# Two stacked recurrences on eight cores: the output addition waits for the state's low part, and TensorE's slot is reordered

## The edit

TensorE's slot puts the second layer's low pass ahead of the first lot. GpSimd's addition of the outputs also waits until VectorE has made the low part of the second layer's state of the later of its two steps (none is made of the last step).

```diff
@@ TensorE
             for at, t, u, lots in slots():
                 if t is not None:
                     first_product(t)
-                input_products(lots[0])
                 if u is not None:
                     if u == 0:
                         pe.wait_ge(w_lo_made[1][W_REC], W_PIECES)
                     pe.wait_ge(hi_made[1], nth_state(1, u - 1))
                     product_lo(1, u, range(K), range(K))
+                input_products(lots[0])
+                if u is not None:
                     pe.wait_ge(lo_made[1], nth_state(1, u - 1))
                     product_hi(1, u, range(K), range(K)).then_inc(rec_done[1], 1)
                 input_products(lots[1])
@@ GpSimd
                 if u is not None and u % 2:
                     pool.wait_ge(h_made[1], u + 1)
                     pool.wait_ge(x1_made, (u + 1) // 2)
+                    if u < T - 1:
+
+                        pool.wait_ge(lo_made[1], nth_state(1, u))
                     first = (u - 1) % 4
                     nc.gpsimd.tensor_tensor(outs[:, u - 1:u + 1], x1[:, u - 1:u + 1], h[1][:, first:first + 2],
                                             ALU.add).then_inc(out_made, 1)
```

## The program it belongs to

```python
# x: (128, 128, 512), cond: (128, 512), all float32
def layer0(h, z, W, b, alpha):            # W: (512, 1024)
    def step(h, z_t):
        gate = sigmoid(h @ Wh.T + z_t @ Wz.T + b)
        h_new = tanh(h * (1 - alpha) + gate * z_t)
        return h_new, h_new
def layer1(x, h0, Wx, Wh, b):
    def step(h, xw_t):
        h = tanh(xw_t + h @ Wh)           # xw = x @ Wx + b
        return h, h
x = x + layer0(cond, x, ...)
x = x + layer1(x, cond, ...)
```

## Baseline

| | before |
|---|---|
| median of 3 runs | 384.7 us (384.52 to 385.45) |
| profiled execution, its own time | 383.89 us |
| profiled span, slowest core | 382.1 us |
| spans of the 8 cores | 377.5 to 382.1 us |
| PE busy | 333.2 us (87%) |
| PEld busy | 312.9 us (82%) |
| DVE busy | 270.7 us (71%) |
| ACT busy | 247.3 us (65%) |
| POOL busy | 132.0 us (35%) |
| PE share of the chain that ended last | 77% |
| PE busy from 80 to 320 us | 239.8 of 240 us, granted clock 1.00 |

### One profiled run, no edit

One profiled execution on the slowest core, in us unless ns is written; L12 is line 12 of the kernel. 1 busy time (PEld: TensorE's weight loads), 2 busy tenths in 40 slices (PEclk: granted clock), 3 DMA queues, 4 the chain that ended last, 5 costly groups with the idle time before them and its releaser, 6 DMA issues.

```text
span 382.1 us, 23120 instructions; the slowest of 8 cores (377.5 to 382.1 us)
## 1 busy us (share of the span) xinstructions
PE 333.2 (87%) x9947; PEld 312.9 (82%) x9947; DVE 270.7 (71%) x1231; ACT 247.3 (65%) x1178; POOL 132.0 (35%) x350
## 2 busy tenths in 40 slices
PE   0108657999999999999999999999999999999973
PEld 0003546899999999999999999999999999999873
DVE  0397567877777777777777777777777777776622
ACT  4553336677777777777777777777777777666621
POOL 2541136433333333333333333333333333333210
PEclk9999856999999999999999999999999999996665
DMA  7992000000000000000001000000000000000000
GB/s 159 321 319 86 2 0 4 2 7 31 3 33 4 33 4 32 5 32 7 31 3 34 3 33 5 31 5 32 4 32 6 24 13 12 26 3 31 5 31 27
DMA packets 5298, 14.10 MB, mean 37 GB/s; under 512 B 838, under 2 KB 1094, under 8 KB 5196
## 3 DMA queue, kind: packets, MB, share of 16 engines
q1 hardware_dynamic: 4896, 12.59, 10.4%
q10 hardware_dynamic: 300, 0.05, 0.1%
HBM read 8.44 MB, written 4.19 MB: 33 GB/s over the span
## 4 chain that ended last, share of the span: by engine, by line
PE 77%; DVE 9%; issue 6%; DMA 4%; ACT 3%; SPq 1%; POOL 1%; ACTq 0%; POOLq 0%; DVEq 0%
PE acc L301 27%; PE acc L291 24%; PE acc L274 14%; PE acc L276 7%; DMA x_in<-x 4%; PE acc L271 2%; DVE x_peak_parts L545 2%; ACT h L469 1%; DVE arg L640 1%; PE gate L237 1%; DVE h_parts L648 1%; DVE w_lo_rec L588 1%; SPq L218 1%; DVE z L627 1%; DVE w_lo_in L588 1%
## 5 line engine op out<-in xcount | busy, mean ns | idle before, releaser
L291 PE MATMUL acc<-h_parts,w_lo_rec 128*128 128x16 f16 x4096 | 160.5, 170 | 10.5 <-ACT h_parts L474 5.7
L301 PE MATMUL acc<-h_parts,w_hi_rec 128*128 128x32 f16 x4096 | 156.2, 178 | 0.7 <-DVE h_parts L648 0.6
L627 DVE TENSOR_REDUCE z<-acc 128x64 f32<-128x128 f32 (+1 forms) x381 | 93.3, 246 | 78.2 <-PE acc L301 55.7
L291 PEld LDWEIGHTS acc<-h_parts,w_lo_rec 128*128 128x128 f16 x4096 | 134.4, 97 | 17.2 <-ACT h_parts L474 7.7
L301 PEld LDWEIGHTS acc<-h_parts,w_hi_rec 128*128 128x128 f16 x4096 | 130.0, 96 | 5.0 <-DVE h_parts L648 0.8
L274 PE MATMUL acc<-x_parts,w_hi_in 128*128 128x128 f16 (+1 forms) x768 | 123.3, 247 | 0.0
L758 POOL TENSOR_TENSOR x_leaked<-h,leak 128x64 f32<-128x64 f32 x127 | 43.5, 343 | 214.2 <-DVE h_parts L648 214.0
L276 PE MATMUL acc<-x_parts,w_lo_in 128*128 128x64 f16 (+1 forms) x768 | 112.9, 209 | 0.0
L648 DVE SCALAR_TENSOR_TENSOR h_parts<-h,h_parts 128x64 f16<-128x64 f32 (+1 forms) x381 | 81.6, 241 | 7.9 <-ACT h_parts L488 4.4
L469 ACT ACTIVATE h<-arg 128x32 f32<-128x32 f32 x256 | 50.8, 228 | 41.2 <-DVE arg L640 39.8
L274 PEld LDWEIGHTS acc<-x_parts,w_hi_in 128*128 128x128 f16 x768 | 73.5, 101 | 2.8
(11 more groups left out here) (89 smaller groups left out, 167.1 us busy)
## 6 DMA issues: line engine op xcount, KB each, us to landing
out<-outs SPq DMA_DIRECT2D x15, 256.0 KB, 2.2
x_in<-x SPq DMA_DIRECT2D x7, 512.0 KB, 15.0
w_rec<-wh SPq DMA_DIRECT2D x4, 512.0 KB, 14.7
w_in<-wz SPq DMA_DIRECT2D x2, 512.0 KB, 5.8
w_in<-wx SPq DMA_DIRECT2D x2, 512.0 KB, 11.9
x_in<-x SPq DMA_DIRECT2D x2, 256.0 KB, 18.4
out<-outs SPq DMA_DIRECT2D x1, 192.0 KB, 1.9
b_rows<-b ACTq DMA_DIRECT2D x6, 2.0 KB
```

Of the source, the lines that this page charges most:

```text
L291: mm = nc.tensor.matmul(acc[:, 0, at, :], w_lo[layer][W_REC][:, k, g * P:(g + 1) * P], h_parts[layer][:, k, 0, :], start=first and step == ...
L301: mm = nc.tensor.matmul(acc[:, :, at, :], w_hi[layer][W_REC][:, k, g * P:(g + 1) * P], h_parts[layer][:, k, :, :], start=False, stop=k == ...
L627: nc.vector.tensor_reduce(z[layer][:, of(ks), :], acc(chunk), AXIS.X, ALU.add).then_inc(z_made[layer], 1)
```

## On the chip

The edit saved 2.5% of the run time.

| | before | after |
|---|---|---|
| median of 4 runs (before: the three above and one more) | 384.87 us (384.52 to 385.45) | 375.62 us (373.57 to 376.37) |
| ratio after to before | | 0.975 (95% interval 0.9708 to 0.9792) |
| profiled span, core 0 | 382.1 us | 373.3 us |
| DVE busy | 270.7 us | 256.3 us |
| PE busy | 333.2 us | 321.9 us |

The kernel is 9.2 us faster. The slot is taken from start to start of VectorE's cut of the second layer's state (the low part: L648 before, L649 after).

A forecast was written before the change was run, and what follows sets the result against it. TensorE was taken to set the pace, busy throughout from 80 to 320 us, so only gaps could be won. About 0.13 us in some 60 odd slots gave 7.8 us at most, 6 taken: 378.7 us, range 375.8 to 385.5.

The forecast's parts named there:

- the loss of a slot: TensorE's wait ahead of the second layer's high pass: about 0.13 us in some 60 odd slots, 7.8 us at most.
- the deduction for the scans: GpSimd's addition may slip between VectorE's two scans, delaying the second some 0.4 us; so 6 us taken of 7.8.
- The cause behind them: GpSimd's addition slows VectorE's second-layer low cut to 0.52 us against 0.21; starting it after the cut spares the high pass waiting.
- the two engines hold each other up: In odd slots GpSimd's addition (0.45 us) and VectorE's low cut (0.52 us) were said to delay one another.
- The strongest way to a slower kernel: Addition ahead of both VectorE scans: first layer's state 0.21 us later in 60 slots, half reaching TensorE, 391 us; slower 0.15.
- The reordering: In TensorE's slot, low pass and lot change places; the high pass keeps its place, no work removed, counted as zero.

## Looking back

### Why the prediction had the right cause and too small a gain

I predicted 378.7 us, range 375.8 to 385.5; measured were 375.62 us, just outside it. Two terms of the sum were wrong and made the gain too small: the loss of a slot and the deduction for the scans. The cause behind them was right.

**The main cause, rightly named.** The gain comes from GpSimd's addition of the outputs no longer starting beside VectorE's cut of the second layer's state, which TensorE's high pass waits for. With GpSimd's new wait alone, TensorE's order as before, the kernel took 373.96 us, 0.9718 of the time before (0.9686 to 0.975). The prediction had the two engines hold each other up. Only the cut was held: the addition took 0.45 us beside it and 0.46 us away from it. Beside an instruction of GpSimd that reads SBUF and had just started, the cut always ended shortly behind it (0.07 to 0.1 us); a fill, which only writes, left it alone. The other kernels of this table have other instructions in place of the addition, and TensorE's old order; times of instructions and slots are means from 100 to 300 us or a little beyond:

| GpSimd's instruction beside the cut | it took | cut | odd slot |
|---|---|---|---|
| none (the wait is there) | | 0.215 us | 2.34 us |
| fill of 256 elements a partition | 0.31 us | 0.215 us | 2.34 us |
| addition of 16 | 0.22 us | 0.27 us | 2.35 us |
| copy of 256 | 0.39 us | 0.44 us | 2.44 us |
| addition of 128 (before) | 0.45 us | 0.51 us | 2.516 us |
| addition of 256 | 0.61 us | 0.67 us | 2.67 us |

Where GpSimd reads, the cut's time follows the instruction's with a slope of one: VectorE, coming second, is held until GpSimd is done. By these rows the odd slot absorbs a cut of up to about 0.35 us and grows one for one beyond it: cuts of 0.44, 0.51 and 0.67 us are 0.09, 0.16 and 0.32 us above 0.35, and the slots 0.10, 0.17 and 0.33 us above 2.34.

The Trainium skill, in SBUF — State Buffer, under "Who interferes with whom", states this as a rule: a VectorE instruction with two inputs in SBUF contends with a GpSimd instruction that reads SBUF, and whichever issues first has the shared read port for the whole of it. The runs agree for the case of GpSimd first: the cut has two SBUF inputs, and was held by additions and by the copy (0.45 us), but not by the fill, which only writes (0.21 us).

**The size of a slot's loss, too small: the step that failed first.** I read the loss at one gap of TensorE, the wait ahead of the high pass, 0.15 us in one odd slot and less in others, and took 0.13 us for some 60 slots. For that gap this is about right (0.12 us on the average from 100 to 310 us: 0.525 us from low pass to high pass in the odd slots, 0.405 in the even ones), but the slot lost 0.17 us (2.516 against 2.34 us). The starts of the cut give it directly: 250.58 to 253.09 is 2.51 us, and from there to the next, the row below, 2.34 us.
```profile
255.43 0.50 DVE L648 SCALAR_TENSOR_TENSOR h_parts<-h,h_parts 128x64 f16<-128x64 f32 x1
```
The rest lies at the end of the slot. VectorE's scans stand behind the cut in its program, so the held cut delayed them too (in the odd slot they start 0.45 us after the cut's start, 250.58 to 251.03, in the even one 0.15 us, 253.09 to 253.24), and with them ScalarE's part of the first layer's state that TensorE needs at the start of the next slot. Before, TensorE, from the start of the high pass to the next slot, with equal lots in between, an odd slot and the even one behind it:
```profile
256.00 0.57 PE L301 MATMUL acc<-h_parts,w_hi_rec 128*128 128x32 f16 x16
256.79 0.46 PE L291 MATMUL acc<-h_parts,w_lo_rec 128*128 128x16 f16 x12
```
```profile
258.39 0.55 PE L301 MATMUL acc<-h_parts,w_hi_rec 128*128 128x32 f16 x16
259.11 0.45 PE L291 MATMUL acc<-h_parts,w_lo_rec 128*128 128x16 f16 x12
```
That is 0.79 us against 0.72. ScalarE's two parts (L474) for the next slot's first product, in the same two slots:
```profile
256.50 0.35 ACT L474 ACTIVATE h_parts<-h 128x32 f16<-128x32 f32 x2
```
```profile
258.74 0.35 ACT L474 ACTIVATE h_parts<-h 128x32 f16<-128x32 f32 x2
```
From the start of the high pass ScalarE's parts come 0.50 us later in the odd slot (256.00 to 256.50) and 0.35 us later in the even one (258.39 to 258.74), so the state is late by 0.15 us against TensorE's work. The first of the two parts, taken alone, lasted 0.23 us and was made at 256.73, 0.06 us ahead of the product at 256.79 that needs it; in the even slot it lasted 0.21 us and was made at 258.95, 0.16 us ahead of 259.11. In 43 odd slots from 100 to 310 us the product started 0.27 to 0.29 us after the start of this part, whatever the lot, against 0.38 us on the average in the even ones. That TensorE waited for it is thus read from the times, not shown by a run of its own. The two waits add up to the same loss: with a lot of the second layer's inputs 0.14 us ahead of the high pass and 0.03 at the end of the slot, with a lot of the first layer's 0.10 and 0.07. With 0.17 us, 60 odd slots with both layers make some 10 us in place of 7.8; the prediction's sum with that, and without the deduction below, gives 374.7 us.

**The deduction for the scans, wrong.** I took 1.8 us off the gain because the addition would slip in between the two scans. It does run beside them, but the two take 0.49 us with it, as much as in slots without it, and the addition took 0.46 us. The trace after agrees (0.49 and 0.46 us), but as the addition started 0.04 us after the second scan (251.34 and 251.30), they don't show what a scan does that starts behind GpSimd's instruction. The strongest way to a slower kernel, in which the addition comes ahead of both scans and holds them (391 us), didn't occur: the addition was released by the cut's end and began 0.25 us into the scans.

**The reordering, rightly counted as no gain.** With it alone the kernel took 1.0021 of the time before (1.0002 to 1.004): low pass and lot change places ahead of a high pass that waits for the same cut. If anything it costs a little; the wait without it (373.96 us) was also 1.7 us quicker than both together (375.62), but the intervals of the two ratios (0.9686 to 0.975 and 0.9708 to 0.9792) overlap, so that cost isn't settled.

**The sum against the traces.** From the first to the last large cut of core 0 the kernel before takes 304.63 us (73.32 to 377.95), the one after 293.87 (75.24 to 369.11), with the wait alone 293.32 and with the order alone 305.29. That is 10.8 us for the whole change. Of it 9.4 us fall on the 55 odd slots up to 340 us of the kernel before (0.17 us each) and nothing on the even ones between them; the other 1.4 us lie in the last 16 slots, where TensorE's granted clock differed too (0.72 before and 0.86 after, from 340 to 360 us), and were not taken apart. In the profiled execution after, core 0 reached the first cut 1.9 us later than before; there TensorE's granted clock was 0.78 from 70 to 80 us, against 1.00 before. Columns of the two rows, before and then after: stretch, length, busy us of PE, PEld, DVE, ACT, POOL, granted clock, DMA share, GB/s:
```profile
70.00:80.00 10.00, 9.79 (x315) 9.30 (x312) 8.05 (x39) 6.73 (x36) 3.45 (x10) 1.00 0.02 4
```
```profile
70.00:80.00 10.00, 9.71 (x282) 9.01 (x280) 7.38 (x36) 6.28 (x33) 3.56 (x9) 0.78 0.01 4
```
So 10.8 us became 8.8 us of core 0's span (382.1 to 373.3). The late clock is not peculiar to the whole change: in the same execution the clock from 70 to 80 us was 1.00 on cores 2 to 6, and with the order alone it was 0.78 on core 2 and 0.92 on core 3, with 1.00 on core 0. Why it is late on some cores stays open.

### What to carry to other kernels

Where a busy engine waits for a short VectorE instruction, look at what GpSimd starts in the same tenth of a microsecond: one instruction that reads SBUF stretched a cut of 0.21 us to 0.51 us, in nearly every odd slot. A wait that moved GpSimd's instruction behind the cut cost nothing here: it then ran beside scans with one input in SBUF (0.49 us with and without it), and GpSimd was idle there before. Don't take a busy share for proof that an engine doesn't wait: TensorE showed 239.8 us busy in 240 before the change, and yet lost 0.17 us in every second slot. Size such a loss by the period from slot to slot, slow slots against quick ones, and not by the one gap where the wait shows; here VectorE handed the delay on to its scans, and they to the next slot's first product.

### What the runs showed of the hardware

- The hold lasts for the whole of GpSimd's instruction, even where that began only 0.01 to 0.06 us ahead: the cut takes 0.04 to 0.06 us more than the instruction, on the average, for lengths of 0.22, 0.39, 0.45 and 0.61 us. A fill of 0.31 us doesn't hold it.
- The other order is not settled by these runs. GpSimd's multiplication by the leak starts 0.16 us into VectorE's cut of an input (0.35 us, two inputs in SBUF) and takes 0.33 us, against 0.29 us in eight of the last slots, where no such cut runs.
- GpSimd's additions grow slowly with size: 0.22 us for 16 elements a partition, 0.45 for 128 and 0.61 for 256, so twice the size held the cut for 0.16 us more and not for 0.45.
